# A two-layer graph kernel: one adjacency check per odd chunk moved from VectorE to ScalarE's Exp passes

## What was changed

In groups 1 to 6 ACT now checks tile 2 of every chunk, where it did so for the chunks 0 and 2 alone. DVE there checks tile 0 of every chunk and no longer tile 2 of the chunks 1 and 3. In those chunks ACT's pass over tile 2 is an Exp in place of a copy, and a second Exp pass follows the four row sums. The array of zero counts has a column for each of the four chunks, and DVE's comparison, once a group, handles four counts in place of two. Groups 0 and 7, and the tiles checked in layer 1, are as before.

```diff
-                nc.sbuf_tensor("zeros", [P, 2, CH // 2], F32) as zeros, \
+                nc.sbuf_tensor("zeros", [P, 2, CH], F32) as zeros, \
...
-        bad_of = bad[:, 0:U * EARLY].rearrange("p (u c m) -> p u c m", c=CH // 2, m=4)[:, :, :, 1]
+        bad_of = bad[:, 0:U * EARLY].rearrange("p (u c m) -> p u c m", c=CH, m=2)[:, :, :, 1]
...
         def act_early(u, c):
 
-            return () if isinstance(u, int) and u in (0, U - 1) or c % 2 else (2,)
+            return () if isinstance(u, int) and u in (0, U - 1) else (2,)
...
                     act.activation(zmarks[:], chunk[:, c % SLOTS, a, :], ACT.Exp, scale=-NEAR_ZERO,
-                                   accum_out=zeros[:, u % 2, c // 2:c // 2 + 1]).then_inc(zeros_counted, 1)
+                                   accum_out=zeros[:, u % 2, c:c + 1]).then_inc(zeros_counted, 1)
...
-                    dve.wait_ge(zeros_counted, w * (CH // 2))
+                    dve.wait_ge(zeros_counted, w * CH)
                     dve.scalar_tensor_tensor(bad_of[:, bass.ds(w, 1), :].rearrange("p o c -> p (o c)"),
-                                             dpart[:, par, 2, :].rearrange("p (c m) -> p c m", m=2)[:, :, 0], float(COLS),
+                                             dpart[:, par, 2, :], float(COLS),
                                              zeros[:, par], ALU.subtract, ALU.not_equal, reverse0=True)
```

## The computation

```python
N, F = 4096, 128        # x: (N, F), adj: (N, N) of zeros and ones, symmetric, ones on the diagonal
# layer 0: attention over the graph
Wh = x @ W0
e = leaky_relu((Wh @ a1)[:, None] + (Wh @ a2)[None, :], 0.2)
attention = softmax(where(adj > 0, e, -9e15), axis=1)
x = layernorm(x + elu(attention @ Wh))
# layer 1: normalised convolution
d = adj.sum(axis=1) ** -0.5
h = (adj * d[:, None] * d[None, :]) @ x
x = layernorm(x + h @ W1.T)
```

## Where the time went without the edit

| what | before |
|---|---|
| median of 3 runs | 446.02 us |
| lowest, highest | 441.98, 446.04 us |
| profiled execution | 444.98 us |
| span of the profile | 443.2 us |
| PE busy | 409.5 us (92%) |
| DVE busy | 374.3 us (84%) |
| ACT busy | 355.1 us (80%) |
| POOL busy | 108.8 us (25%) |
| DMA, mean | 280 GB/s |

### Its profile

How to read it: one execution, slowest core, us unless ns; L and a number is a source line. 1 busy time by engine, 2 the same in 40 slices (tenths; PEclk the granted TensorE clock), 3 DMA queues, 4 the chain that set the end, 5 groups by cost and what they waited for, 6 DMA issues and landing times.

```text
span 443.2 us, 8651 instructions
## 1 busy us (share of the span) xinstructions
PE 409.5 (92%) x3060; PEld 380.6 (86%) x3060; DVE 374.3 (84%) x748; ACT 355.1 (80%) x611; POOL 108.8 (25%) x115
## 2 busy tenths in 40 slices
PE   4959999999999999999999999998899999999970
PEld 3949999999999999999999899996577688888960
DVE  1478899999999999999999999954887768999982
ACT  2479678798798798798798597369999999999940
POOL 0060002022022022022022023032200047456661
PEclk9988999999999999999999999999999999999995
DMA  7859977889889888888888867028999956999930
GB/s 252 334 192 365 351 282 223 283 265 344 274 264 345 273 297 316 270 312 303 264 279 338 298 224 292 1 97 332 399 412 369 389 200 208 335 329 362 355 149 33
DMA packets 36487, 124.19 MB, mean 280 GB/s; under 512 B 4352, under 2 KB 5024, under 8 KB 36192
## 3 DMA queue, kind: packets, MB, share of 16 engines
q1 hardware_dynamic: 33904, 115.03, 73.1%
q0 software_dynamic: 2496, 8.65, 5.0%
q10 hardware_dynamic: 48, 0.02, 0.0%
HBM read 115.28 MB, written 8.40 MB: 279 GB/s over the span
## 4 chain that ended last, share of the span: by engine, by line
PE 48%; DVE 20%; ACT 13%; issue 9%; DMA 4%; POOL 4%; DVEq 1%; SPq 0%; POOLq 0%; ACTq 0%
PE acc L505 38%; ACT wide L728 11%; DVE marks L856 8%; DVE blk L948 5%; PE tb L437 5%; PE acc L450 2%; DVE h L1076 2%; POOL blk L828 2%; DVE stats L1004 2%; POOL rstd L775 1%; PE acc L543 1%; DMA feat<-in_adj 1%; DMA adj<-in_adj 1%; DMA adjT<-in_x 1%; DVE mv L1013 1%
## 5 line engine op out<-in xcount | busy, mean ns | idle before, releaser
L505 PE MATMUL acc<-feat,blk 128*128 128x129 f32 x2048 | 244.0, 277 | 6.2 <-DVE blk L948 6.2
L505 PEld LDWEIGHTS acc<-feat,blk 128*128 128x128 f32 x2048 | 236.4, 193 | 8.7 <-DVE blk L948 7.7
L948 DVE SCALAR_TENSOR_TENSOR blk<-r_row,q_col,tb 128x512 f32<-128x512 f32 x256 | 179.7, 740 | 13.7 <-PE acc L505 8.8
L543 PE MATMUL acc<-wide,y_sb 128*128 128x512 f32 (+1 forms) x576 | 122.2, 371 | 4.1 <-ACT wide L728 4.1
L728 ACT CAST wide<-adjT 128x1024 fp32r<-128x1024 uint8 x128 | 122.6, 1047 | 0.4 <-PE acc L543 0.4
L611 ACT ACTIVATE adj<-chunk 128x1024 uint8<-128x1024 f32 x116 | 121.0, 1046 | 0.4 <-ACT adjT L651 0.4
L543 PEld LDWEIGHTS acc<-wide,y_sb 128*128 128x128 f32 x576 | 95.5, 189 | 28.3 <-ACT wide L728 12.4
L658 ACT COPY adjT<-tb 128x512 int32<-128x512 int32 x64 | 36.8, 577 | 52.2 <-DVE blk L948 52.1
L856 DVE SCALAR_TENSOR_TENSOR marks<-chunk 128x1024 uint8<-128x1024 f32 x48 | 67.1, 1398 | 0.0
L856 DVE SCALAR_TENSOR_TENSOR marks<-feat 128x1024 uint8<-128x1024 f32 x42 | 52.2, 1242 | 6.5 <-DMA feat<-in_adj 3.0
L437 PE MATMUL tb<-eye,adj 128*128 128x128 f32 x256 | 38.9, 277 | 0.0
(11 more groups left out here) (89 smaller groups left out, 227.1 us busy)
## 6 DMA issues: line engine op xcount, KB each, us to landing
chunk<-in_adj SPq DMA_DIRECT2D x128, 512.0 KB, 5.1
feat<-in_adj SPq DMA_DIRECT2D x42, 512.0 KB, 5.8
adj<-in_adj SPq DMA_DIRECT2D x26, 512.0 KB, 5.6
y_scratch<-yp POOLq DMA_DIRECT2D x8, 512.0 KB, 6.5
adjT<-in_x SPq DMA_DIRECT2D x4, 512.0 KB, 6.0
x<-in_x SPq DMA_DIRECT2D x8, 256.0 KB, 7.3
x_scratch<-x POOLq DMA_DIRECT2D x8, 256.0 KB, 2.9
y_sb<-y_scratch SPq DMA_DIRECT2D x1, 2048.0 KB, 8.6
```

Of the source, the lines that this page charges most:

```text
L505: last = pe.matmul(sums[:, a // 2, a % 2, :], blk[:, k % RING, a * P:(a + 1) * P], feat[:, k, 0:F + 1], start=(k == 0 and a % 2 == 0), sto ...
L543: last = pe.matmul(acc[:, bank, rows], y_sb[:, t, part, :], wide_at(n, half)[:, t % group, :], start=(t == 0 and part == 0), stop=(t == JB ...
L948: dve.scalar_tensor_tensor(blk[:, k % RING, :], r_row[:, par, :], q_col[:, k:k + 1], tb_byte[:, k // QUAD % BANKS, :, k % QUAD], ALU.max, ...
```

## Timing with the edit

The edit saved 1.3% of the run time.

| | before | after |
|---|---|---|
| median, us | 444.2 (4 runs; 441.98 to 446.04) | 438.5 (4 runs; 437.5 to 439.89) |
| ratio, 95% interval | | 0.987 (0.983 to 0.991) |
| profiled execution, us | 444.98 | 439.47 |
| span of its profile, us | 443.2 | 437.6 |
| DVE busy, us | 374.3 | 361.9 |

By these medians the kernel became 5.7 us faster. A further run of the kernel before took its median from 446.0 to 444.2.

A forecast was written before the change was run, and what follows sets the result against it. TensorE was taken to set the pace in groups 1 to 6, losing time to waits for DVE's weights tiles. Removing 0.83 us a group, six times, gave 5.0 us: 446.0 less 5.0 is 441.0 us, range 437.0 to 444.5.

The forecast's parts named there:

- TensorE sets the pace: Groups 1 to 6: TensorE is busy 33.4 of every 34 us; a group needs 32.1 us and takes 33.07.
- The place counts, not the amount: Groups 1 to 6: removing the third quad's check, about 1.2 us, ends TensorE's 0.76 us wait; the seventh quad's gives nothing.
- ACT absorbs the passes: Groups 1 to 6: ACT's added work, 2.3 to 2.5 us a group, fits its 5.6 us of idle time a group.
- The rival: Groups 1 to 6: ACT's passes of 1.24 us hold TensorE's transposes, 14.9 us more, 456 us; slower by over 1%: 0.05.
- the gain of a group: Groups 1 to 6: 0.83 us a group (4.84 against 4.01 between transposes), six times, 5.0 us.
- elsewhere: Groups 1 to 6: about 0.15 us of the missing 1.0 a group, outside the 0.76 us weights-tile wait.
- faster by over 1%: Whole kernel: the outcome of a gain above 1%, chance 0.55; within 1% had 0.40.
- Group 7 keeps its wait: Group 7: its wait stays; the gain was counted six times only, for groups 1 to 6.

The follow-up runs named there:

- the longer series of before: The kernel before, unchanged, run more often for the follow-up experiments: median of 19 runs 443.94 us (441.3 to 445.7).

## Review

### Why the prediction was right, and where its sum was off

The prediction was 441.0 us, a gain of 5.0; measured were 438.5 us and a gain of 5.7 (5.4 against the longer series of before).

The main cause, shown: DVE, which makes the weights tiles, fell behind TensorE in the third to fifth quad of a group because it made two checks in the third; taking one of them away ends these waits of TensorE. With that one check alone moved to ACT the kernel took 437.85 us against 443.94 before, all of the gain. With only the other one moved, which DVE made in the seventh quad, it took 445.5.

**TensorE sets the pace.** Right. In the stage it was busy for 194.4 of 198 us before and 197.9 after, and a quad takes 4.01 us in both. The rest of the time for a group was its waits for weights tiles, so the gain in a group could be no larger than they were. The Trainium skill, "Perfetto Trace Analysis", section "Identifying the Most-Contended Engine", asks to judge how close TensorE is to its limit by its rate of matmul work and the busy share of its weight loads, and not by the busy share of its matmuls. Here the loads went from 192.6 to 197.7 of 198 us, so the two busy shares agree.

**The place counts, not the amount.** Right. The prediction said that the check in the third quad stands in a chain (check, check, layer-0 step, check) that ends in the late weights tile, and that the one in the seventh gives nothing. DVE was busy for 191.6 of 198 us before, and "DVE is the busy engine, so every pass off it counts" would have been a natural reading. It fails since the ring of four tiles lets DVE lead by one quad only. DVE waits 0.43 us for TensorE just ahead of the third quad, before the change and with the seventh quad's check moved alone, and what was saved before that is lost there. The Trainium skill, "Perfetto Trace Analysis", section "Optimization Strategy", says that a gap which repeats can mean too few buffers; the gap of 0.76 us a group here fits that as well as it fits too much work at one place. Only the work was changed in these runs. A deeper ring was not tried, so it stays open whether it would have brought the same.

**ACT absorbs the passes.** Right. With the twelve passes on ACT and DVE's checks kept, the time was 444.98 against 443.94 us (ratio 1.0019, 0.9994 to 1.0045), and with the checks dropped and no passes on ACT it was 438.02, as with them (438.5). ACT had 30.1 us of waits for DVE in the stage, spread ahead of its copies of the second, fourth and sixth quad; after the change it is 13.2. The passes were put at 2.3 to 2.5 us a group; with them alone added ACT was busy for 12.0 us more in six groups, about 2.0 each. The rival, that ACT's new passes hold up TensorE's transposes and make it 456 us, did not come about: TensorE shows no wait for ACT in the stage. "Perfetto Trace Analysis", section "Optimizing Scalar/DVE Operations", of the Trainium skill, says that offloading from a saturated DVE to ScalarE may make sense. The runs agree for one of the two checks and show for the other that a busy DVE alone is not the condition.

**The step that was mis-sized is the gain of a group.** The sum took 0.83 us, what the wait in the fifth quad costs, six times. The 0.15 in the third quad was called "elsewhere" and left standing. Both belong to the same check: DVE makes it between the third and the fourth weights tile of the quad, and TensorE waits for the fourth. A middle group gained 0.99 (33.08 to 32.09 us). Group 6 had waits of 0.65 and 0.60 one after the other, as its fifth quad has two checks for group 7, and gained 1.22, with a wait of 0.26 left. The stage gave 6.0 us where 5.0 were forecast, of which 0.4 were lost again in layer 1, to a load; the medians differ by 5.7. The rest of the distance between the 441.0 that was predicted and the 438.5 measured, 1.8 us, is the time that the sum started from: the median of before was 446.0 when the sum was made and 444.2 with one run more. That is chance of the runs and no part of the mechanism. The branch "faster by over 1%", given 0.55, came true by the median (1.3%), while the interval reaches down to 0.9%.

**Group 7 keeps its wait.** Right: 0.76 us at 276.90 before, and the same at 270.93 after.

### What to carry to other kernels

Where a slower engine feeds a paced one through a short ring, find the wait in the trace and walk back from it to the last place where the feeder itself waited for a free buffer: in this kernel only work between these two points was worth moving, and what lay ahead of that place was free. Of two like pieces of work that left DVE here, one gave 1.3% and the other nothing. The engine that takes the work needs its idle time between its own deadlines, which a wait table of that engine shows.

### What the runs showed of the hardware

The same check of 128x1024 elements takes 1.22 us at some places and 1.71 at others. In the stage every check of more than 1.24 us meets a pass of GpSimd over 128x512 elements in SBUF, and the passes of GpSimd over 128x4 slow none. Before, in group 2, DVE and then POOL:

```profile
105.16 1.72 DVE L856 SCALAR_TENSOR_TENSOR marks<-chunk 128x1024 uint8<-128x1024 f32 x1
```

```profile
105.19 0.61 POOL L780 TENSOR_SCALAR x<-x 128x512 f32<-128x512 f32 x1
```

After, in the same group, DVE comes 0.15 us ahead of POOL:

```profile
104.33 1.22 DVE L856 SCALAR_TENSOR_TENSOR marks<-chunk 128x1024 uint8<-128x1024 f32 x1
```

```profile
104.48 1.54 POOL L780 TENSOR_SCALAR x<-x 128x512 f32<-128x512 f32 x1
```

Now the check is fast and the pass of POOL takes 1.54 us, not 0.61: it ends 0.47 us after the check. This fits what the Trainium skill says in "SBUF — State Buffer", section "SBUF: two separate sides": a DVE operation with two SBUF inputs and a GpSimd operation that reads SBUF take a shared pair of ports by turns, and whichever comes second waits for all of the first. The first pair of lines shows a limit of the reading: there the record has DVE 0.03 us ahead, and yet DVE was the one that took longer, so at so small a distance the starts do not tell which came first.

The 0.5 us that the collision adds to a check in the third quad is part of the lag that made TensorE wait. One group shows what such a delay costs. With only the seventh quad's check moved, the third quad's two checks took 3.43 us in group 2 (1.22 and 2.21, the second against a late GpSimd pass) and 3.00 in group 3, and the groups took 33.50 and 33.06 us: the whole 0.4 reached TensorE. No run took the collision away alone, so what its removal would have given is argued and not measured.
